# Attention scores of even and odd heads on the two row halves of TensorE, two heads per PSUM pair in a ring of three

### What does this kernel compute?

```python
x = x + 0.5 * _L0_ffn_ref(_layernorm(x), ...)
x = x + _L0_attn_ref(_layernorm(x), ...)      # the stage of the change
x = x + 0.5 * _L0_ffn_ref(_layernorm(x), ...)
x = x + 0.5 * _L1_ffn_ref(_layernorm(x), ...)
x = x + _L1_attn_ref(_layernorm(x), ...)
x = x + 0.5 * _L1_ffn_ref(_layernorm(x), ...)

def _L0_attn_ref(X, Wq, Wk, Wv, Wo, ...):     # X: 8 x 512 x 128
    Q, K, V = (X @ W for W in (Wq, Wk, Wv)), each as B x 16 heads x 512 x 16
    Q1, Q2 = (Q[..., :8], Q[..., 8:])
    K1, K2 = (K[..., :8], K[..., 8:])
    A1 = where(causal, Q1 @ K1.T * scaling, -inf)
    A2 = where(causal, Q2 @ K2.T * scaling, -inf)
    attn = softmax(A1) - lam * softmax(A2)
    O = attn @ V
    O = O / rms(O) * rms_scale * 0.2
    return O.reshape(B, N, 256) @ Wo
```

### What was edited?

The rows of even heads now lie in partitions 0 to 47 and those of odd heads in 64 to 111, each followed by its three rows of the maximum, and `qs` no longer has a copy with zeros for each head. A score matmul contracts over 48 rows (51 with the maximum) of one row half of the array, and the matmuls of an even and an odd head are issued one behind the other, into the two banks of one pair. The mask of 128 columns on 128 rows becomes two of 64 columns on 64 rows for each head, with constants of their own. Turned and unturned scores share one ring of three bank pairs, in the fixed order of `JOBS`; the unturned scores run two whole groups ahead. One ScalarE instruction takes the exponentials of two heads, and one VectorE instruction the row maxima of two heads, or of four in the two smallest blocks, so a group has 8 exponential instructions in place of 16, and 6 maximum instructions in place of 11. The zeroing of `qs` is gone.

```diff
@@ -1020,14 +1020,13 @@
     width = lambda qt: (qt + 1) * P
     start_q = lambda kt: kt * P
 
-    units = []
-    for qt in range(J):
-        per = {1: 4, 2: 2}.get(qt + 1, 1)
-        units += [(qt, list(range(i, i + per)), T // per) for i in range(0, 4, per)]
-    NU = len(units)
-    LEAD = (7 * NU) // 4 + 1
-    quota = lambda s: -(-NU * (s + 1) // 4) + LEAD
-    UNIT_AFTER = (0, 2)
+    JOBS = [[("T", 0, 0), ("S", 3, 0), ("T", 0, 1), ("S", 3, 1)], [("T", 1, 0), ("S", 2, 0), ("T", 1, 1), ("S", 2, 1)],
+            [("T", 2, 0), ("S", 1, None), ("T", 2, 1)], [("T", 3, 0), ("S", 0, None), ("T", 3, 1)]]
+    AHEAD = 2
+    ROW = 64
+    group_jobs = [job for slot_jobs in JOBS for job in slot_jobs]
+    s_jobs = [job for job in group_jobs if job[0] == "S"]
+    NT_, NS_ = 2 * J, len(s_jobs)
...
+    class Ring:
+
+        SLOTS = 3
+
+        def __init__(self):
+            lead = [("S", u // NS_, u % NS_) for u in range(AHEAD * NS_)]
+            groups = [self.numbered(job, g) for g in range(G + 1) for job in group_jobs]
+            self.jobs = lead + groups
+            self.first = len(lead) + len(group_jobs)
+            self.body = G * len(group_jobs)
+            self.place = {job: n - self.first for n, job in enumerate(self.jobs)}
+
+        def numbered(self, job, g):
+            kind, tile, p = job
+            return (kind, g, 2 * tile + p) if kind == "T" else (kind, g + AHEAD, s_jobs.index(job))
+
+        def slot(self, job):
+            return (self.place[job] + self.body) % self.SLOTS
+
+        def last_in_it(self, job):
+            n = self.place[job] + self.first
+            for older in reversed(self.jobs[:n]):
+                if self.slot(older) == self.slot(job):
+                    return older
+            return None
+
+    order = Ring()
...
-        qs = sb("qs", [P, 2, maps, H // 2, 2, T], BF16)
+        qs = sb("qs", [P, 2, maps, H // 2, T], BF16)
...
-        s_psum = ps("s_psum", [P, 2, T], F32)
-        sT_psum = ps("sT_psum", [P, 4, T], F32)
+        zeros = sb("zeros", [P, J, 2, 2], F32)
+        s_ring = ps("s_ring", [P, Ring.SLOTS, 2, T], F32)
...
-                            rows = slice(g * HALF, (g + 1) * HALF)
-                            sp.dma_start(qs[rows, par, c, :, g, :],
+                            rows = slice(g * ROW, g * ROW + HALF)
+                            sp.dma_start(qs[rows, par, c, :, :],
...
-                    for s in range(3):
-                        to = qs[ROWS + s:ROWS + s + 1, par, c, pair:pair + 2, :, :].rearrange("o a b n -> o (a b) n")
-                        sp.dma_start(to, maxT[4 * s:4 * s + 4, g % 2, :]).then_inc(max_stored[g % 2], 16)
+                    for hp in range(2):
+                        r = ROW * hp + HALF
+                        for l in range(2):
+                            own = 6 * hp + 3 * l
+                            sp.dma_start(qs[r:r + 3, par, c, pair + l, :], maxT[own:own + 3, g % 2, :])\
+                                .then_inc(max_stored[g % 2], 16)
...
-                    nc.gpsimd.memset(qs[:, n].rearrange("p b c d e -> p (b c d e)").bitcast(F32), 0.0)
...
-                def max_unit(n, u, b_of, par, g):
-
-                    qt, heads, pitch = units[u % NU]
-                    W = width(qt)
-                    if u % (NU * G) == 0:
-                        pe.wait_ge(stack_loaded[par], 64 * maps * (b_of // 2 + 1) if isinstance(b_of, int)
-                                   else 32 * maps * (b_of - par) + 64 * maps)
-                    pe.wait_ge(s_free, n + 1)
-                    pe.sem_inc(st.tick, 1)
-                    for k, i in enumerate(heads):
-                        c, pair, hp = head_of(g, i)
-                        out = s_psum[:, u % 2, k * pitch:k * pitch + W]
-                        last = mm(out, qs[0:ROWS, par, c, pair, hp, qt * P:(qt + 1) * P], ks[0:ROWS, par, c, pair, 0:W],
-                                  start=True, stop=True)
-                        last = mm(out[:, W - P:W], ident16[:, :], causal_q[:, :], start=False, stop=True,
-                                  skip_group_check=True)
+                def wait_slot(b, job):
+
+                    older = order.last_in_it(job)
+                    if older is not None:
+                        kind, g, n = older
+                        if kind == "T":
+                            pe.wait_ge(prob_ready, NT_ * (G * b + g) + n + 1)
+                        else:
+                            pe.wait_ge(s_free, NS_ * (G * b + g) + n + 1)
+                        pe.sem_inc(st.tick, 1)
+
+                def scores(b, job, par):
+
+                    _, g, n = job
+                    _, qt, p = s_jobs[n]
+                    W, slot = width(qt), order.slot(job)
+                    wait_slot(b, job)
+                    for k, l in enumerate(range(2) if p is None else [p]):
+                        c, pair, _ = head_of(g % G, 2 * l)
+                        out = [s_ring[:, slot, hp, k * W:(k + 1) * W] for hp in range(2)]
+                        for hp in range(2):
+                            r = ROW * hp
+                            mm(out[hp], qs[r:r + HALF, par, c, pair, qt * P:(qt + 1) * P], ks[r:r + HALF, par, c, pair, 0:W],
+                               start=True, stop=True, skip_group_check=True)
+                        for half in range(2):
+                            for hp in range(2):
+                                r, at = ROW * hp, W - P + half * ROW
+                                last = mm(out[hp][:, at:at + ROW], later_w[r:r + ROW, half, :], later_m[r:r + ROW, 0, :],
+                                          start=False, stop=True, skip_group_check=True)
                     last.then_inc(s_in_psum, 1)
 
-                def score(n, par, g, kt, i, first=False):
-
-                    c, pair, hp = head_of(g, i)
+                def scores_turned(b, job, par):
+
+                    _, g, n = job
+                    kt, p = divmod(n, 2)
+                    c, pair, _ = head_of(g % G, 2 * p)
+                    q0, slot = start_q(kt), order.slot(job)
+                    wait_slot(b, job)
+                    for hp in range(2):
+                        r = ROW * hp
+                        mm(s_ring[:, slot, hp, q0:T], ks[r:r + HALF + 3, par, c, pair, kt * P:(kt + 1) * P],
+                           qs[r:r + HALF + 3, par, c, pair, q0:T], start=True, stop=True, skip_group_check=True)
+                    for half in range(2):
+                        for hp in range(2):
+                            r, at = ROW * hp, q0 + half * ROW
+                            last = mm(s_ring[:, slot, hp, at:at + ROW], later_w[r:r + ROW, 2 + half, :], later_m[r:r + ROW, 1, :],
+                                      start=False, stop=True, skip_group_check=True)
+                    last.then_inc(sT_in_psum, 1)
+
+                def pv(gg, par, g, kt, first=False):
+
                     q0 = start_q(kt)
-                    if not first:
-                        pe.wait_ge(prob_ready, n - 3)
-                        pe.sem_inc(st.tick, 1)
-                    out = sT_psum[:, i, q0:T]
-                    last = mm(out, ks[0:ROWS + 3, par, c, pair, kt * P:(kt + 1) * P], qs[0:ROWS + 3, par, c, pair, hp, q0:T],
-                              start=True, stop=True)
-                    last = mm(out[:, 0:P], ident16[:, :], causal_k[:, :], start=False, stop=True,
-                              skip_group_check=True)
-                    last.then_inc(sT_in_psum, 1)
-
-                def pv(gg, par, g, kt, first=False):
-
-                    q0 = start_q(kt)
-                    pe.wait_ge(prob_ready, 16 * gg + 4 * kt + 4)
+                    pe.wait_ge(prob_ready, NT_ * gg + 2 * kt + 2)
...
-                def slot(b, par, s, g, kt, todo, first=False):
-
-                    own, gm = (par, g) if g < G else (1 - par, 0)
-                    n = 16 * G * b + 4 * s
+                def slot(b, par, g, kt):
+
                     if kt == 0:
-                        pe.wait_ge(max_stored[g % 2], 24 * G * b + 48 * (g // 2 + 1))
-                    for i in range(4):
-                        score(n + i, own, gm, kt, i, first=first and kt == 0)
-                        if i in UNIT_AFTER:
-                            some_units(b, par, todo[UNIT_AFTER.index(i):][:1])
+                        pe.wait_ge(max_stored[g % 2], 32 * G * b + 64 * (g // 2 + 1))
+                    for job in JOBS[kt]:
+                        numbered = order.numbered(job, g)
+                        if job[0] == "T":
+                            scores_turned(b, numbered, par if g < G else 1 - par)
+                        else:
+                            if numbered[1:] == (G, 0):
+                                pe.wait_ge(stack_loaded[1 - par], 32 * maps * (b + 1 - (1 - par)) + 64 * maps)
+                            scores(b, numbered, par if g + AHEAD < G else 1 - par)
 
                 def body(b, par):
```

(120 more changed lines are left out.)

32 lines of the change are left out of this document (13 added, 19 removed).

### What did one profiled run look like?

How to read it: one execution, slowest core, us unless ns; L and a number is a source line. 1 busy time by engine, 2 the same in 40 slices (tenths; PEclk the granted TensorE clock), 3 DMA queues, 4 the chain that set the end, 5 groups by cost and what they waited for, 6 DMA issues and landing times. The chain is left out here.

```text
span 2473.8 us, 39683 instructions
## 1 busy us (share of the span) xinstructions
PE 1779.9 (72%) x10236; PEld 979.0 (40%) x10236; DVE 1473.9 (60%) x2831; ACT 975.3 (39%) x2201; POOL 860.2 (35%) x860
## 2 busy tenths in 40 slices
PE   3391489989998998999349089997545454559998
PEld 3281145545554554555338034443212221224443
DVE  4021256656665665666402156664999999956666
ACT  1150146556664665656025044443111111124444
POOL 2404513323332332323230510111867777721110
PEclk9996579999999998999569589998555555569999
DMA  5123642442424334243512300001000000010000
GB/s 164 53 68 83 148 87 54 92 89 45 79 54 80 68 77 79 54 79 66 139 53 66 104 20 17 8 17 51 0 26 13 13 13 13 8 45 17 17 17 13
DMA packets 169333, 135.40 MB, mean 55 GB/s; under 512 B 15281, under 2 KB 162156, under 8 KB 167116
## 3 DMA queue, kind: packets, MB, share of 16 engines
q1 hardware_dynamic: 165080, 125.01, 22.0%
q0 software_dynamic: 4096, 8.40, 1.2%
HBM read 75.13 MB, written 57.41 MB: 54 GB/s over the span
## 5 line engine op out<-in xcount | busy, mean ns | idle before, releaser
L1540 DVE TENSOR_REDUCE s_row_max<-s_s_psum 128x1 f32<-128x384 f32 (+3 forms) x735 | 453.3, 639 | 223.0 <-PE s_s_psum L1345 212.3
L1469 ACT ACTIVATE s_prob<-s_sT_psum 128x512 f32<-128x512 f32 (+3 forms) x1040 | 398.4, 444 | 231.1 <-PE s_sT_psum L1359 223.2
L1343 PE MATMUL s_s_psum<-s_ks,s_qs 96*128 96x128 bf16 (+3 forms) x1070 | 293.5, 307 | 32.1 <-DMA s_ks<-s_stack 13.5
L1357 PE MATMUL s_sT_psum<-s_qs,s_ks 99*128 99x512 bf16 (+3 forms) x1040 | 293.0, 305 | 32.4 <-issue 25.2
L1359 PE MATMUL s_sT_psum<-causal_k,ident 128*128 128x128 bf16 x1040 | 221.3, 221 | 0.0
L1345 PE MATMUL s_s_psum<-causal_q,ident 128*128 128x128 bf16 x1070 | 212.3, 224 | 0.0
L194 POOL TENSOR_TENSOR s_var_eps<-s_mean_var,eps 128x4 f32<-128x4 f32 x37 | 7.4, 200 | 577.3 <-DVE s_mean_var L187 577.3
L1745 POOL TENSOR_TENSOR s_weighted<-s_prob,s_raw 128x2048 f32<-128x2048 f32 x33 | 180.3, 5465 | 66.8 <-ACT s_prob L1811 66.8
L1371 PE MATMUL s_pv_psum<-s_prob,s_va 128*32 128x512 f32 (+3 forms) x2072 | 197.0, 446 | 0.0
L1343 PEld LDWEIGHTS s_s_psum<-s_ks,s_qs 96*128 96x128 bf16 x1070 | 104.8, 99 | 193.7 <-issue 162.3
L743 PE MATMUL s_u_psum<-s_xT,s_w_up 128*128 128x512 f32 x328 | 170.6, 602 | 3.2 <-DVE s_gated L919 3.2
(11 more groups left out here) (201 smaller groups left out, 3374.1 us busy)
## 6 DMA issues: line engine op xcount, KB each, us to landing
s_stack<-s_parts SPq DMA_DIRECT2D x80, 192.0 KB, 2.8
s_qs<-s_stack SPq DMA_DIRECT2D x40, 384.0 KB, 9.5
s_ks<-s_stack SPq DMA_DIRECT2D x40, 384.0 KB, 10.9
s_stack<-s_parts SPq DMA_DIRECT2D x80, 128.0 KB, 2.8
s_x_in<-x_after SPq DMA_DIRECT2D x38, 256.0 KB, 2.9
s_w<-in_L_ffn_w SPq DMA_DIRECT2D x32, 256.0 KB
x_after<-s_x_out SPq DMA_DIRECT2D x24, 256.0 KB, 3.1
s_xs<-sorted_x SPq DMA_DIRECT2D x46, 128.0 KB, 2.1
```

The costliest lines, as they stand in the source:

```text
L1343: last = mm(out, qs[0:ROWS, par, c, pair, hp, qt * P:(qt + 1) * P], ks[0:ROWS, par, c, pair, 0:W], start=True, stop=True)
L1357: last = mm(out, ks[0:ROWS + 3, par, c, pair, kt * P:(kt + 1) * P], qs[0:ROWS + 3, par, c, pair, hp, q0:T], start=True, stop=True)
L1469: nc.scalar.activation(prob[:, (4 * kt + i) % 8, q0:T], sT_psum[:, i, q0:T], ACT.Exp, scale=SCALE)\
L1540: nc.vector.tensor_reduce(row_max[:, g % 2, 4 * qt + heads[0]:4 * qt + heads[-1] + 1], scores, AX.X, ALU.max)\
```

### How long did it take before?

| | |
|---|---|
| median of 3 runs | 2477.7 us (2471.3 to 2483.0) |
| the profiled execution, span from its first to its last instruction | 2473.8 us |
| mean granted TensorE clock, as a share of full speed | 0.831 |
| TensorE matmuls busy | 1779.9 us (72%) |
| VectorE busy | 1473.9 us (60%) |
| ScalarE busy | 975.3 us (39%) |
| GpSimd busy | 860.2 us (35%) |

### What did the forecast say?

TensorE was taken to bound the attention stage. Score work falling from 6.1 us towards 3.0, less 1 us ring waits and 0.5 us masks, was netted at 1.4 us per group, times 65 about 90 us: 2388 us, range 2325 to 2475.

### What happened to the run time?

Slower: a run takes 2.9% more time than it did.

The changed kernel takes 2547.7 us (median of 4 runs, 2544.8 to 2548.4) against 2476.2 us before: a ratio of 1.0286 with a 95% interval of 1.0269 to 1.0303, so 2.9% slower. The spans of the two profiled executions are 2543.0 and 2473.8 us, 69.2 us apart.

What follows compares the result with a forecast made beforehand.

Steps and rivals of the forecast that it cites:

- 6.1 us of score work: Attention stage, TensorE: score matmuls and masks per group of four heads fall from 6.1 us towards 3.0 if streams overlap.
- ring waits: Attention stage: 14 jobs per group share three PSUM slots in strict order; TensorE waits, taking back 1 us per group.
- masks 0.5 us: Attention stage, TensorE: four 64-column mask matmuls per pair instead of two of 128, with weight loads, another 0.5 us.
- net gain of 1.4 us: Attention stage: what remains per group after the give-backs, times 65 groups about 90 us.
- strongest opposite: Attention stage: halves do not overlap, or TensorE waiting for the ring gets the lower clock; about 2540 us; slower 0.15.
- the bound: Attention stage: TensorE sets the pace, busy 93.5 of 100 us at full clock; VectorE 65.4, ScalarE 62.8.
- 1.4 us less on ScalarE: Attention stage: 8 two-head exponentials instead of 16, fixed part about 0.17 us each, take 1.4 us off per group.

### Why was the prediction wrong?

The prediction was 2388 us: TensorE paces the stage, pairing two heads halves 6.1 us of score work per group of four heads, ring waits give back 1 us, masks 0.5 us, and 65 groups at a net gain of 1.4 us make 90 us. (Its own terms add up to 1.6 us, 104 us in all; beside the miss this is little.) The measured time was 2547.7 us against 2476.2. The outcome that the prediction held for its strongest opposite, 2540 us with TensorE waiting for the ring at the lower clock, is what came, mechanism and all; that its figure is so near is luck, since the 1 us more per group behind it was set without a working.

**The main cause.** TensorE's saved work was turned into waiting for drains, and into a lower clock. Over two batches (16 groups) its work at full clock fell from 183.1 to 142.8 us, but its idle time rose from 19.7 to 57.6 us, of which waits for ScalarE's exponentials and VectorE's maxima rose from 2.2 to 36.7 us, and the granted clock fell from 0.96 to 0.86, worth another 16 us by estimate (busy time times the share of the clock that is missing). When exponentials and maxima read only half of their columns, with TensorE's work as it was, the changed kernel became 84 us faster and the kernel before only 29, and 53 of the 71 us between them disappeared (18 were left).

**Right: the bound and the saving.** TensorE did pace the kernel before, and two heads do stream side by side on the two row halves: two matmuls of 512 columns with their masks took 0.28 us, one head had taken 0.27. The work saved is 40 us in 16 groups by the estimate above, 2.5 us per group. From the starts of the matmuls at full clock it is 3.1: the score matmuls and masks of a group took 6.3 us before and take 3.2. Why the two differ was not looked into. The 0.5 us for more masks was not there (four of 64 columns took 0.06 us, as long as one of 128).

**Wrong: the size of the ring's waits.** They were put at 1 us per group and measured 34.5 us more than before in 16 groups, 2.2 us per group. The sum looked at busy time per group, where ScalarE and VectorE have room, and not at the order. The old layout had four banks for turned scores and two for the others: a slot's four turned tiles and two unturned ones could be issued before any of their drains had ended. With three pairs for both kinds, the fourth job of a slot has to wait until the first pair is drained, and the drain of a pair takes 1.0 to 1.2 us (a single bank's took 0.6 to 0.7), for TensorE's 0.28 us of writing. Whatever delays that one drain stops TensorE. In the groups with a projection two copies on ScalarE stood ahead of it and made a wait of 2.2 us; moving one of them behind the first exponential gave 34 us. The same move in the kernel before gave 18 us, so it is not all the ring's. That it is not the place of one job shows in the run that also moved the fourth wide job to the next slot: the time stayed at 2517 us, and the waits turned up at the jobs of 384 and 256 columns that were now fourth. A longer ring was not tried; that its length counts is argued from this.

The Trainium skill says in TensorEngine Tiling (Array Packing), section PSUM Bottleneck, that tiling speeds up TensorE and not the emptying of PSUM, and that after a fourfold speedup the copies out of PSUM may become the bottleneck. This case agrees at a twofold one, with an addition: neither drain engine was full (ScalarE 119 and VectorE 124 us busy of 224); it was the wait for a single drain, at one pair at a time, that counted.

**Wrong: the clock was no term of the sum.** It stood only in the opposite case. The changed kernel ran at 0.86 of full speed in these batches, which cost 23 us in place of 8. The clock has two levels here, full and half. In the kernel before, the lower one was granted in these batches only round the pauses of 8 to 9 us at the loop's turns; in the changed kernel it was granted in ten stretches of the two batches, one of them from 833.8 us on, just behind a wait of 2.23 us for the ring. It does not hang on the ring's waits alone: with half drains these fell from 146.5 to 57.8 us over the stage, and the clock rose only from 0.85 to 0.88, with 0.98 in the kernel before with the same cut. What part of it is owed to the waits that are left and what part to the pairs' shorter work was not separated.

**Wrong: 1.4 us less on ScalarE.** This stood beside the sum and not in it. It was the fixed part of eight instructions, from mean durations. But neighbours in a row overlap: four single exponentials of 512 columns took 2.04 us together in the kernel before, two double ones 1.92 us here. ScalarE's busy time fell by 6.7 us in 16 groups, 0.4 us per group.

**Beside the main cause.** 8 us lie ahead of the first turned scores, where TensorE waits 17.8 us for the first group's maxima instead of 5.7. Issuing the 3 MB load of the stacks later gave 2544 us, no gain: the waits for stored maxima were as long in sum (36 us against 32), at other groups. These waits are also the next limit behind the ring: from 350 us on they were 14.5 us in the changed kernel, 39.1 with ScalarE's copy moved, and 51.4 with half drains.

**Open.** What the pairing would gain with PSUM enough for its drains was not measured. Changing the order of issue left the pairs side by side (2542 us), and masks on all 128 rows brought in a cost of their own (3337 us). Between the kernels with half drains the changed one still loses 18 us, although its work at full clock over the stage is about 160 us less by the estimate: it has 53 us more of waits for drains, 46 us more of waits for stored maxima, and its clock of 0.88 against 0.98 costs some 62 us more. No run separates these.

### What carries over to other kernels?

Before speeding up the engine that paces a stage, count how many jobs it can issue before it needs a buffer back, and how long one drain holds one: a job of 0.28 us on three buffers that are held for over 1 us each stops at the fourth, however idle the draining engines look on average. Then ask what the next wait is: here the waits for stored maxima grew as those for the ring shrank. Sharing one ring in strict order between two consumers ties each to the other's worst delay, so a delay on one of them, here a copy ahead of an exponential, stops the producer. A saving on TensorE is to be booked at the clock that the shorter work will be granted, and not at the one in the profile before.

### What did the runs show of the hardware that was not expected?

- Score matmuls of 48 or 51 rows that alternate with masks on 128 rows start every 0.16 us at 128 columns and full clock, where 128-column matmuls of the kernel before, which do not alternate in this way, start every 0.06 us; the kernel with such masks took 3337 us. The Trainium skill says in TensorEngine Tiling (Array Packing), section Key Properties, that changing the tiling mode drains TensorE. The trace agrees, at 0.10 us for each change.
- In that same kernel the granted clock was 0.54 over 100 us in which TensorE's records are busy for all 100: a TensorE that never looks idle in the profile can still be at the lower of its two levels, half of full speed, most of the time.
- Putting a head's masks ahead of the other head's score matmul did not separate the two streams: the odd head's score matmul of 512 columns started within 0.02 us of the even head's, and all four masks 0.22 us behind, though two of the masks stood ahead of it in the program.
